# Sums in front of three norms' roots moved from GpSimd to VectorE, with the five engines' orders laid out anew

**Trace summary.** How to read it: one execution, slowest core, us unless ns; L and a number is a source line. 1 busy time by engine, 2 the same in 40 slices (tenths; PEclk the granted TensorE clock), 3 DMA queues, 4 the chain that set the end, 5 groups by cost and what they waited for, 6 DMA issues and landing times. The chain is left out here.

```text
span 1717.9 us, 40681 instructions
## 1 busy us (share of the span) xinstructions
PE 1516.7 (88%) x10930; PEld 1133.7 (66%) x10930; DVE 1351.9 (79%) x4333; ACT 1105.7 (64%) x4356; POOL 945.5 (55%) x848
## 2 busy tenths in 40 slices
PE   4777889999999999999999999999999999887773
PEld 3555667777777777777777767776767677655452
DVE  4678778888888888888888888888888888765431
ACT  3576766767777776667667677666667677654231
POOL 2133546666656655566666665565665665455433
PEclk8889999999999999999999999999999999999897
DMA  5001122222222222222222222222222222222221
GB/s 155 8 27 37 35 37 49 50 50 49 44 41 44 49 49 48 49 50 51 51 42 48 40 46 49 49 49 49 51 43 42 42 47 50 39 40 46 42 34 21
DMA packets 141737, 79.08 MB, mean 46 GB/s; under 512 B 31909, under 2 KB 137165, under 8 KB 141261
## 3 DMA queue, kind: packets, MB, share of 16 engines
q0 software_dynamic: 46208, 34.37, 13.8%
q1 hardware_dynamic: 94349, 41.90, 9.6%
q10 hardware_dynamic: 960, 0.20, 0.1%
HBM read 33.16 MB, written 43.26 MB: 44 GB/s over the span
## 5 line engine op out<-in xcount | busy, mean ns | idle before, releaser
L460 POOL DMA_INDIRECT out<-ys,xt x264 | 417.7, 1582 | 492.6 <-DMA out<-ys,xt 334.3
L444 POOL DMA_INDIRECT routed<-fx,slot x256 | 262.2, 1024 | 136.2 <-issue 70.9
L1128 PEld LDWEIGHTS bank<-w_s,hsT 128*128 128x128 f32 (+1 forms) x1584 | 204.1, 192 | 50.0 <-issue 44.5
L1128 PE MATMUL bank<-w_s,hsT 128*128 (+1 forms) x1584 | 226.5, 279 | 8.5 <-ACT hsT L613 7.7
L1107 PE MATMUL bank<-w_s,xT 128*128 x528 | 206.6, 473 | 21.8 <-ACT xT L606 20.4
L549 ACT ACTIVATE p<-ub,nm 128x128 f32<-128x128 f32 x512 | 198.5, 391 | 33.5 <-DVE nm L769 32.8
L909 DVE SCALAR_TENSOR_TENSOR hg<-sg,bank 128x341 f32<-128x341 f32 x264 | 133.8, 507 | 91.5 <-ACT sg L600 90.6
L1111 PE MATMUL bank<-w_s,xT 128*128 x528 | 197.5, 456 | 0.0
L600 ACT ACTIVATE sg<-bank 128x341 f32<-128x341 f32 x264 | 120.0, 455 | 96.1 <-PE bank L1107 94.3
L560 ACT ACTIVATE p<-bank,nm 128x128 f32<-128x128 f32 x512 | 180.4, 371 | 1.8 <-DVE nm L775 1.7
L948 PE MATMUL bank<-ident,p 128*128 128x128 f32 x1024 | 157.1, 276 | 17.0 <-ACT yU L586 9.0
(11 more groups left out here) (165 smaller groups left out, 3424.8 us busy)
## 6 DMA issues: line engine op xcount, KB each, us to landing
xt<-routed SPq DMA_DIRECT2D x264, 65.0 KB, 1.9
xs<-in_x SPq DMA_DIRECT2D x32, 256.0 KB, 3.1
out<-bs SPq DMA_DIRECT2D x32, 256.0 KB, 2.3
out<-ys,xt POOLq DMA_INDIRECT x264
routed<-fx,slot POOLq DMA_INDIRECT x256
w_s<-in_w SPq DMA_DIRECT2D x2, 1364.0 KB
adj<-in_adj SPq DMA_DIRECT2D x32, 64.0 KB, 2.8
w_s<-in_w SPq DMA_DIRECT2D x2, 512.0 KB
```

Of the source, the lines that this page charges most:

```text
L444: pool.indirect_dma_start(routed, bass.IndirectOffsetOnAxis(slot[p][:, i:i + 1], 0), fx[i // GB][p][:, i % GB, :], None).then_inc(S[f"sc{p ...
L460: pool.indirect_dma_start(out_rows, bass.IndirectOffsetOnAxis(xt[r][:, C:C + 1].bitcast(I32), 0), ys[r][:], None, compute_op=ALU.add, **bo ...
L1128: last = pe.matmul(y_p[:, 0:C], hsT[r % 2][0:n, c, :], w2_s[0:n, bass.ds(e, 1), c, :].rearrange("p a c -> p (a c)"), start=c == 0, stop=c ...
```

**Starting point.**

| | value |
|---|---|
| median of three runs | 1717.44 us |
| profiled execution | 1719.73 us, span 1717.9 us |
| PE (TensorE matmuls) | 1516.7 us, 88% |
| DVE (VectorE) | 1351.9 us, 79%, 4333 instructions |
| ACT (ScalarE) | 1105.7 us, 64%, 4356 instructions |
| POOL (GpSimd) | 945.5 us, 55%, 848 instructions |
| mean DMA | 46 GB/s |

**Computes.**

```
x = x + gnn(layernorm(x), adj)          # e = leaky(a_src + a_dst), masked, softmax, times h = xn W
x = x + ffn(layernorm(x)):
    h   = rmsnorm(v, ln1);  q, k, v2 = h wq, h wk, h wv; rope; causal softmax; v + y wo
    f   = rmsnorm(v, ln2);  top 2 of softmax(f router), weights normed
    out = v + sum_e weight_e * (silu(f w1_e) * (f w3_e)) w2_e
```

**Modification.** Three small steps move from GpSimd to VectorE: `ve_g` (variance plus epsilon, in `nx`), `va` (two sums from one variance, in `na`) and `ve_t` (mean square plus epsilon, in a new VectorE step `ms`). The powers stay on GpSimd. GpSimd had waited for the statistics and then for its own sum; it now waits for the sum alone. VectorE's lists get a step `T.ms`. The copy of the expert tiles' turned rows (`E.x`) is on ScalarE before and after. All the lists in FILLING, ORDER and DRAINING are new for every engine; only those of ORDER are shown in full, and the others change in the same manner.

```diff
 ORDER = {
     "pe": """
-        F.x.7 T.yT G.xn F.u.7 G.h F.t.6 A.hN G.p1.0 F.d.6 A.q E.x.0 T.wo F.t.7 E.u.0 G.o1.0 F.d.7 E.x.1 G.p1.1 E.u.1 E.t.0 A.k G.v1.0 E.d.0
-        G.p1.2 E.x.2 T.f E.t.1 E.u.2 A.s2.0 E.d.1 E.x.3 T.lg E.t.2 G.o1.1 E.u.3 A.o2.0 E.d.2 A.s2.1 T.rank G.v1.1 A.v2.0 E.x.4 G.o1.2 E.u.4
-        G.p1.3 G.v1.2 E.t.3 E.x.5 A.s2.2 E.d.3 E.u.5 A.o2.1 E.t.4 G.o1.3 A.s2.3 A.v2.1 G.v1.3 A.o2.2 G.ot E.d.4 E.x.6 A.v2.2 E.t.5 E.u.6
-        A.o2.3 E.d.5 A.v2.3""".split(),
+        F.x.7 T.yT F.t.6 G.xn F.u.7 G.h F.d.6 A.hN G.p1.0 F.t.7 A.q E.x.0 T.wo E.u.0 G.o1.0 G.p1.1 F.d.7 E.x.1 A.k G.v1.0 E.t.0 E.u.1 G.p1.2
+        E.d.0 E.x.2 T.f E.u.2 E.t.1 A.s2.0 E.d.1 E.x.3 T.lg G.o1.1 E.t.2 E.u.3 A.o2.0 A.s2.1 T.rank G.v1.1 A.v2.0 E.x.4 E.d.2 G.o1.2 E.u.4
+        G.p1.3 E.t.3 E.x.5 A.s2.2 G.v1.2 E.d.3 A.o2.1 E.u.5 G.o1.3 A.s2.3 A.v2.1 G.v1.3 E.t.4 A.o2.2 G.ot E.x.6 E.d.4 A.v2.2 E.t.5 A.o2.3
+        E.u.6 E.d.5 A.v2.3""".split(),
     "dve": """
-        G.xn T.yT A.hN F.u.7 F.g.7 G.p1.0 F.d.6 A.q E.u.0 T.wo E.g.0 F.d.7 G.p1.1 E.u.1 T.f E.g.1 A.kk E.d.0 G.p1.2 E.u.2 E.g.2 A.s2.0 E.d.1
-        T.lg E.d.2 E.u.3 E.g.3 A.s2.1 T.rank E.u.4 E.g.4 G.p1.3 A.s2.2 N.nx E.d.3 T.tab A.s2.3 E.u.5 G.ot E.g.5 E.d.4 A.rb M.na E.u.6 E.d.5
-        E.g.6""".split(),
+        G.xn A.hN F.u.7 T.yT F.g.7 F.d.6 G.p1.0 A.q E.u.0 T.wo E.g.0 F.d.7 G.p1.1 T.ms A.kk E.u.1 T.f E.g.1 E.d.0 G.p1.2 E.u.2 A.s2.0 E.d.1
+        E.g.2 T.lg E.u.3 A.s2.1 E.g.3 T.rank E.d.2 E.u.4 E.g.4 G.p1.3 A.s2.2 N.nx E.d.3 T.tab E.u.5 A.s2.3 G.ot E.d.4 E.g.5 A.rb M.na E.u.6
+        E.d.5 E.g.6""".split(),
     "act": """
-        F.x.7 G.xn F.u.7 G.h F.t.6 A.hN E.x.0 G.p1.0 F.t.7 E.u.0 A.v G.o1.0 E.x.1 T.wo E.u.1 E.t.0 A.kk G.p1.1 E.x.2 E.t.1 E.u.2 T.f E.x.3
-        G.v1.0 A.s2.0 E.t.2 G.o1.1 T.lg A.o2.0 E.u.3 G.p1.2 G.v1.1 E.x.4 E.u.4 G.o1.2 A.s2.1 E.t.3 E.x.5 A.v2.0 G.v1.2 G.p1.3 A.s2.2 E.u.5
-        A.o2.1 G.o1.3 A.v2.1 G.v1.3 E.t.4 A.o2.2 A.s2.3 T.rank E.x.6 A.v2.2 E.t.5 E.u.6 A.o2.3 A.v2.3""".split(),
+        F.x.7 F.t.6 G.xn F.u.7 G.h A.hN E.x.0 G.p1.0 E.u.0 F.t.7 A.v G.o1.0 E.x.1 T.wo E.t.0 E.u.1 G.v1.0 A.kk E.x.2 G.p1.1 E.u.2 E.t.1 T.f
+        E.x.3 A.s2.0 G.o1.1 T.lg E.u.3 E.t.2 A.o2.0 G.p1.2 G.v1.1 E.x.4 G.o1.2 E.u.4 A.s2.1 A.v2.0 E.t.3 E.x.5 G.v1.2 G.p1.3 A.s2.2 E.u.5
+        A.o2.1 G.o1.3 A.v2.1 T.rank G.v1.3 E.t.4 A.o2.2 A.s2.3 E.x.6 A.v2.2 E.t.5 A.o2.3 E.u.6 A.v2.3""".split(),
     "pool": """
-        F.s.6 T.ms F.s.7 E.s.0 E.s.1 E.s.2 T.sc.0 T.sc.1 T.sc.2 N.nx T.sc.3 T.sc.4 E.s.3 G.ot T.sc.5 T.sc.6 M.na T.sc.7 E.s.4 E.s.5""".split(),
+        F.s.6 T.ms F.s.7 E.s.0 E.s.1 T.sc.0 T.sc.1 T.sc.2 N.nx T.sc.3 E.s.2 G.ot T.sc.4 T.sc.5 M.na T.sc.6 T.sc.7 E.s.3 E.s.4 E.s.5""".split(),
     "sp": """
-        F.l.7 E.l.0 E.l.1 E.l.2 E.l.3 E.l.4 N.nx E.l.5 T.f E.l.6""".split(),
+        F.l.7 E.l.0 E.l.1 E.l.2 E.l.3 E.l.4 T.f E.l.5 N.nx E.l.6""".split(),
 }
...
                     if late(n, 1):
                         pool.wait_ge(S["xn"], 4 * n)
-                    pool.wait_ge(S["mv_g"], 4 * n + 4)
-                    pool.tensor_scalar(ve_g[:], mv_g[:, :, 1], EPS_LN, None, ALU.add).then_inc(S["ve_g"], 1)
                     pool.wait_ge(S["ve_g"], n + 1)
                     pool.tensor_tensor(rstd[:], ve_g[:], half[:, 0, :], ALU.pow).then_inc(S["rstd"], 1)
...
-                    pool.wait_ge(S["mv_a"], 4 * a + 4)
+                    pool.wait_ge(S["va"], a + 1)
                     if late(a, 1):
                         pool.wait_ge(S["hN"], 4 * a)
-                    v = mv_a[:, :, 1]
-                    pool.tensor_scalar(va[:, 0, :], v, EPS_LN, None, ALU.add)
-                    pool.tensor_scalar(va[:, 1, :], v, 1.0 + EPS_RMS, EPS_RMS * EPS_LN, ALU.mult, ALU.add).then_inc(S["va"], 1)
-                    pool.wait_ge(S["va"], a + 1)
                     pool.tensor_tensor(rr[:], va[:], half[:], ALU.pow).then_inc(S["norm_a"], 1)
...
-                    pool.wait_ge(S["sq"], t + 1)
-                    pool.tensor_scalar(ve_t[:], ms[:], 1.0 / C, EPS_RMS, ALU.mult, ALU.add).then_inc(S["ve_t"], 1)
                     pool.wait_ge(S["ve_t"], t + 1)
...
+                    dve.wait_ge(S["mv_g"], 4 * n + 4)
+                    dve.tensor_scalar(ve_g[:], mv_g[:, :, 1], EPS_LN, None, ALU.add).then_inc(S["ve_g"], 1)
...
+                    dve.wait_ge(S["mv_a"], 4 * a + 4)
+                    v = mv_a[:, :, 1]
+                    dve.tensor_scalar(va[:, 0, :], v, EPS_LN, None, ALU.add)
+                    dve.tensor_scalar(va[:, 1, :], v, 1.0 + EPS_RMS, EPS_RMS * EPS_LN, ALU.mult, ALU.add).then_inc(S["va"], 1)
...
+                def ms_():
+                    dve.wait_ge(S["sq"], t + 1)
+                    if late(t, 1):
+                        dve.wait_ge(S["r3"], t)
+                    dve.tensor_scalar(ve_t[:], ms[:], 1.0 / C, EPS_RMS, ALU.mult, ALU.add).then_inc(S["ve_t"], 1)
```

More of the change, by code:

```diff
@@ L56 @@
     "pe": """
-        F.x.7 F.t.6 F.u.7 G.xn F.d.6 T.yT G.h A.hN G.p1.0 F.t.7 A.q E.x.0 T.wo E.u.0 G.p1.1 F.d.7 G.o1.0 E.x.1 A.k E.t.0 E.u.1 G.p1.2 E.d.0
-        E.x.2 A.s2.0 E.t.1 E.u.2 T.f E.d.1 G.v1.0 T.lg E.x.3 G.o1.1 E.u.3 E.t.2 A.s2.1 T.rank G.v1.1 A.o2.0 E.d.2 E.x.4 G.p1.3 E.u.4 G.o1.2
-        A.v2.0 E.t.3 E.x.5 G.v1.2 A.s2.2 E.d.3 A.o2.1 E.u.5 E.t.4 G.o1.3 A.s2.3 A.v2.1 G.v1.3 A.o2.2 E.x.6 G.ot E.d.4 E.u.6 A.v2.2 E.t.5
-        A.o2.3 E.d.5 A.v2.3""".split(),
+        F.t.6 F.x.7 G.xn T.yT F.u.7 G.h A.hN F.d.6 G.p1.0 A.q T.wo E.x.0 F.t.7 G.p1.1 E.u.0 G.o1.0 F.d.7 A.k E.x.1 E.t.0 G.p1.2 E.u.1 E.d.0
@@ L61 @@
+        G.v1.0 A.s2.0 E.x.2 E.t.1 T.f E.u.2 G.o1.1 E.d.1 T.lg E.x.3 E.t.2 E.u.3 A.s2.1 A.o2.0 T.rank G.v1.1 E.d.2 E.x.4 G.p1.3 E.u.4 G.o1.2
+        E.t.3 E.x.5 A.v2.0 G.v1.2 A.s2.2 E.d.3 E.u.5 E.t.4 A.o2.1 G.o1.3 A.s2.3 G.v1.3 A.v2.1 E.x.6 G.ot A.o2.2 E.d.4 E.u.6 E.t.5 A.v2.2
+        E.d.5 A.o2.3 A.v2.3""".split(),
     "dve": """
-        G.xn A.hN F.u.7 F.d.6 F.g.7 N.nx T.yT G.p1.0 A.q E.u.0 T.wo E.g.0 F.d.7 G.p1.1 E.u.1 A.kk E.g.1 E.d.0 T.f A.s2.0 G.p1.2 E.u.2 E.d.1
-        E.g.2 T.lg E.u.3 A.s2.1 E.g.3 T.rank E.d.2 E.u.4 G.p1.3 E.g.4 A.s2.2 E.d.3 T.tab E.u.5 A.s2.3 E.g.5 G.ot E.d.4 A.rb E.u.6 E.g.6 M.na
@@ L64 @@
-        E.d.5""".split(),
+        G.xn A.hN F.u.7 N.nx F.d.6 T.yT F.g.7 G.p1.0 A.q T.wo E.u.0 F.d.7 E.g.0 G.p1.1 A.kk E.u.1 T.ms E.d.0 E.g.1 T.f A.s2.0 G.p1.2 E.u.2
+        E.g.2 E.d.1 T.lg E.u.3 A.s2.1 E.g.3 E.d.2 T.rank E.u.4 G.p1.3 E.g.4 A.s2.2 E.d.3 T.tab E.u.5 A.s2.3 G.ot E.g.5 E.d.4 E.u.6 M.na
+        E.g.6 A.rb E.d.5""".split(),
     "act": """
-        F.x.7 F.t.6 F.u.7 G.xn G.h A.hN G.p1.0 E.x.0 E.u.0 F.t.7 A.v T.wo E.t.0 E.x.1 E.u.1 A.kk G.o1.0 G.p1.1 E.t.1 E.x.2 E.u.2 T.f G.v1.0
-        A.s2.0 E.x.3 E.u.3 T.lg G.o1.1 E.t.2 G.p1.2 G.v1.1 A.o2.0 E.x.4 A.s2.1 E.u.4 G.o1.2 E.t.3 E.x.5 A.v2.0 G.v1.2 G.p1.3 A.s2.2 A.o2.1
@@ L68 @@
-        G.o1.3 E.u.5 E.t.4 A.v2.1 G.v1.3 A.s2.3 A.o2.2 E.x.6 E.u.6 A.v2.2 E.t.5 A.o2.3 T.rank A.v2.3""".split(),
+        F.x.7 G.xn F.t.6 F.u.7 G.h A.hN E.x.0 G.p1.0 F.t.7 A.v E.u.0 G.o1.0 T.wo E.x.1 E.t.0 A.kk E.u.1 G.p1.1 G.v1.0 E.x.2 E.t.1 E.u.2 T.f
+        E.x.3 A.s2.0 T.lg E.u.3 E.t.2 G.o1.1 G.p1.2 G.v1.1 E.x.4 A.s2.1 E.u.4 A.o2.0 G.o1.2 E.x.5 A.v2.0 E.t.3 G.v1.2 G.p1.3 A.s2.2 E.u.5
+        G.o1.3 A.o2.1 G.v1.3 A.v2.1 E.t.4 E.x.6 A.s2.3 E.u.6 A.o2.2 E.t.5 A.v2.2 A.o2.3 T.rank A.v2.3""".split(),
@@ L69 @@
     "pool": """
-        F.s.6 F.s.7 T.ms E.s.0 E.s.1 T.sc.0 E.s.2 T.sc.1 E.s.3 T.sc.2 T.sc.3 N.nx T.sc.4 G.ot T.sc.5 T.sc.6 M.na T.sc.7 E.s.4 E.s.5""".split(),
+        F.s.6 T.ms F.s.7 E.s.0 E.s.1 T.sc.0 T.sc.1 E.s.2 N.nx E.s.3 T.sc.2 T.sc.3 G.ot T.sc.4 T.sc.5 M.na T.sc.6 T.sc.7 E.s.4 E.s.5""".split(),
     "sp": """
-        F.l.7 N.nx E.l.0 E.l.1 E.l.2 E.l.3 E.l.4 E.l.5 E.l.6 T.f""".split(),
+        N.nx F.l.7 E.l.0 E.l.1 E.l.2 E.l.3 E.l.4 E.l.5 E.l.6 T.f""".split(),
 }
@@ L96 @@
     "pe": """
-        F.x.7 T.yT F.t.6 G.xn F.u.7 G.h A.hN F.d.6 G.p1.0 A.q E.x.0 T.wo F.t.7 E.u.0 G.p1.1 G.o1.0 F.d.7 E.x.1 A.k E.t.0 E.u.1 G.v1.0 G.p1.2
-        E.x.2 E.d.0 E.u.2 E.t.1 T.f G.o1.1 A.s2.0 E.d.1 E.x.3 T.lg G.v1.1 E.t.2 A.s2.1 E.u.3 A.o2.0 T.rank E.d.2 E.x.4 G.o1.2 E.u.4 G.p1.3
-        E.t.3 E.x.5 A.v2.0 G.v1.2 A.s2.2 E.d.3 E.u.5 G.o1.3 E.t.4 A.o2.1 G.v1.3 A.s2.3 G.ot A.v2.1 E.d.4 A.o2.2 E.x.6 E.t.5 A.v2.2 E.u.6
+        F.x.7 T.yT F.t.6 G.xn F.u.7 G.h A.hN F.d.6 G.p1.0 A.q E.x.0 G.p1.1 T.wo F.t.7 E.u.0 F.d.7 G.o1.0 E.x.1 A.k E.t.0 E.u.1 G.v1.0 G.p1.2
@@ L100 @@
+        E.x.2 E.d.0 E.u.2 E.t.1 T.f A.s2.0 G.o1.1 E.x.3 E.d.1 T.lg G.p1.3 E.t.2 G.v1.1 E.u.3 A.s2.1 T.rank E.d.2 E.x.4 A.o2.0 G.o1.2 E.u.4
+        E.t.3 A.v2.0 G.v1.2 E.x.5 A.s2.2 E.d.3 E.u.5 E.t.4 G.o1.3 A.o2.1 G.v1.3 A.s2.3 G.ot A.v2.1 E.d.4 A.o2.2 E.x.6 A.v2.2 E.t.5 E.u.6
         A.o2.3 E.d.5 A.v2.3""".split(),
     "dve": """
-        G.xn A.hN T.yT F.u.7 F.d.6 F.g.7 G.p1.0 A.q E.u.0 T.wo E.g.0 F.d.7 G.p1.1 A.kk E.u.1 E.g.1 E.d.0 T.f G.p1.2 E.u.2 N.nx A.s2.0 E.g.2
-        E.d.1 T.lg E.u.3 E.g.3 T.rank A.s2.1 E.d.2 E.u.4 G.p1.3 E.g.4 A.s2.2 E.d.3 T.tab E.u.5 G.ot A.s2.3 E.d.4 E.g.5 M.na E.u.6 A.rb E.g.6
```

(16 more changed lines are left out.)

**After the run.** New time over old: 1.0029, so close to no change.

The changed kernel took 1721.97 us in the median of 42 runs (1710.57 to 1731.01), against 1716.53 us (1711.10 to 1722.95) for the kernel before. The ratio is 1.0029, with a 95% interval of 1.0019 to 1.0040: slower by 0.3%. The profiled execution took 1721.23 us with a span of 1719.4 us.

What follows compares the result with a forecast made beforehand. The prediction took TensorE to set the pace in the steady part, busy 202.0 of 215 us at full clock. It summed 1717 - 12 (new lists) + 7 (moved sums) to 1712 us, with a range of 1690 to 1737.

Steps and rivals of the forecast that it cites:

- The step on the new lists: Steady TensorE order: steps put before the turnings of xn and hN fill part of their waits, saving 10 to 15 us.
- The step on the moved sums: On VectorE: four small operations for each of 32 groups, 21 us in all, a quarter to a half showing: plus 5 to 10 us.
- The rival it named: Around softmaxes and expert gates VectorE limits; its 21 us all reaches TensorE, reshuffle gains nothing: 1738 us; no chance given.

**Why the prediction was wrong.**

It expected 1712 us, 5 us faster; the kernel became 5.4 us slower (1721.97 against 1716.53). The time lies in the range of 1690 to 1737 us, but on the other side of no change. Both terms of the sum, minus 12 us for the new lists and plus 7 us for the moved sums, had the wrong sign: measured, they are some plus 26 and minus 21 us. That the time lies inside the range is luck, since two large errors nearly cancel.

**The main cause.** The change is a gain and a larger loss. The sums on VectorE, with the old lists, took 1.2% off (ratio 0.9879). The new lists then put 1.5% on (1.0029 / 0.9879), and the sum is plus 0.3%. The loss is in one place: in GpSimd's new steady list the power of the second RMS norm stands behind four expert scatters instead of three, each about 4.1 us behind the other because it waits for the one before to land. The power then starts 1.8 us behind the start of its sum instead of 0.3, VectorE's scaling of the rows waits for it, and TensorE idles 28.7 us in front of the turning of those rows between 250 and 1450 us, where it had idled 0.2. Putting that power in front of the last of these scatters, a swap of two neighbours in one list, brought the kernel to 1689.86 us, 2.0% under the changed kernel, with that idle time at 0.0. Putting GpSimd's whole steady list back gave 1693.50 us, and the idle time was again 0.0. With the sums left on GpSimd the new lists cost twice as much, 3.0% (1770.94 us), because the small sum stands behind that fourth scatter too (it starts 3.8 us behind its input, not 0.44) and because TensorE's clock fell at 15 of the waits, down to 0.98 on average between 250 and 1450 us.

**The step on the new lists: minus 12 us.** It read from TensorE's rows that the waits for the turning of xn and hN (the rows after the first and the second layer norm) would be filled by steps put in front of them. They did shrink, with the one for the experts' hidden rows from 15.7 to 7.9 us in 400. The step that failed is that the sum held nothing for a new wait: the prediction said that new waits can't be seen and would take back some more. This one could be seen: counting the expert scatters between the last row scatter and T.ms in GpSimd's two lists gives three and four, and the trace of the kernel before shows what one costs, about 4.1 us from start to start. On top of the moved sums the new lists measured plus 1.5%, some 26 us, and not minus 12. Without the order of GpSimd's steady list they seem to gain, though less than was forecast: with that list put back or with the one swap, the kernel was some 6 and 10 us faster than with the moved sums alone, with intervals that overlap. The gain is small in part because a new wait came in front of the causal mask too, 13 us between 250 and 1450 us, and because the wait for hN, 11.8 us there, was worth filling only once. It goes with the old lists as soon as its sum is on VectorE (0.5 us), and it goes with the new lists while the sum is still on GpSimd (0.1 us).

**The step on the moved sums: plus 5 to 10 us.** It priced VectorE's extra work at 0.65 us a group, and that was about right: 0.74 measured. It then let a quarter to a half of it show through, and said that taking the sums off GpSimd is worth nothing, since GpSimd waits a third of the time in front of scatters. Measured with the old lists, the three sums together are worth minus 21 us in 1720.75, and the one of the second layer norm alone minus 18 in 1719.73. GpSimd's idle time lies mostly in front of the scatters, and next to none of it in front of the power of the second layer norm. Where the variance of that norm came, GpSimd was in the middle of its row scatters, and the two small sums (0.32 and 0.21 us, and the steps between them) delayed the power rr, for which VectorE waited in each of 25 groups, 19.1 us in all, and TensorE behind it 11.8 us. That VectorE's work costs something by itself isn't excluded; its cost is hidden in the gain. An engine's total of waits is no slack for an operation that never waits itself.

**The rival it named: 1738 us, all of VectorE's work on TensorE's path.** It didn't happen, and the sums alone show it: with all of that work on VectorE the kernel was faster. The change ended on the slower side, but through GpSimd's order.

**What it had right.** TensorE sets the pace, its work was untouched, and most of each difference is in its idle time. Not all: the prediction took the full clock of the steady part as given, and over the whole span the clock was 0.973 before and 0.968 after. By an estimate from these two, 0.005 of 1718 us, TensorE had some 9 us less of full clock.

**What stays open.** The new lists of TensorE, VectorE and ScalarE were never run apart, so the new wait in front of the causal mask and the later squares on ScalarE (0.8 us a group) have no price of their own. The new lists lengthen the end, from the last scaling of z (the second layer norm's own result, written beside hN) on, from 202.1 to 206.2 us. With GpSimd's draining list put back it was 203.0 us, yet that kernel took 1729.65 us, since its steady part was slower in the profile: TensorE waited 37.0 us for the rows of the second RMS norm instead of 28.7, and the clock fell six times instead of twice. Why those waits were longer isn't known.

**What to carry to other kernels.**

An in-order list has two kinds of entries: those that wait for a transfer, and short ones that others wait for. Before you judge a new order, count how many transfer waits stand in front of each short entry with a reader on the busy engine, and multiply by their spacing; one more scatter here was 4.1 us, more than the 2.0 us of slack that the reader had. If the busy engine is TensorE, look at its clock as well: here it fell at the longer of these waits. And to find what a small operation is worth, look at who waits for its result and whether its own engine was free when its input came, not at how long the operation is or how idle its engine is on average. A change that brings several such things at once can hide a gain of 1.2% under a loss: run its parts alone.

**What the runs showed of the hardware.**

- Accumulating scatters issued from GpSimd, each waiting for the one before, stand 4.06 to 4.17 us apart in the medians of the eight traces, of which about 1.55 us is the issue. The profile page of the changed kernel gives 3.3 us from issue to landing for them. The Trainium skill (DMA: Bandwidth & Descriptors, Anatomy of one DMA — SWDGE (gpsimd) path) puts the fixed cost of such a DMA at about 2.0 us, most of it the receipt of the last write. The traces here have more for these scatters, and they decide.
- TensorE's clock fell at its waits. Between 250 and 1450 us of the eight traces it went to the lower level 24 times, and 23 of these fell together with a wait of 1.8 to 3.9 us for the rows of the second RMS norm (15 with the new lists alone, 6 with the draining list put back, 2 in the changed kernel). Other waits as long left it up. With the new lists alone the turning of those rows took 317 ns a matmul, against 272 ns with the swap.
- The four scalings of those rows on VectorE (`fx`, 128x128 each) took 0.28 us each, but the first of them 1.19 us in the kernel before and 1.30 us in the changed kernel, in the median of the groups in which GpSimd ran an addition or the power beside it. With the swap it ran alone in 24 of 26 groups and took 0.28 us as well. So an operation on GpSimd can hold up one on VectorE by 0.9 to 1.0 us.
- The same power of 128x4 took 1.04 us on GpSimd in the median with the swap, where it started 1.9 us or more behind the last scatter's start in 25 of 26 groups, and 1.63 us in the changed kernel, where it started 1.0 us behind in 23 of 25. It isn't that alone: in the kernel before it was 1.52 us in the median, at 1.9 to 3.7 us behind a scatter's start. The profile lets the power and the scatter overlap, and spans on GpSimd are rough.
- The changed kernel's 42 runs spread over 20.4 us, those of the kernel before over 11.9 us. In the changed kernel the time goes with the clock: the fastest run, 1710.57 us, had 0.973, the slowest, 1731.01 us, 0.965. Whether the clock or the waits vary first was not tested.
